# Token table of a routed feed-forward: one float16 value per token, place one-hots laid tile by tile, first 8 entries first

**Trace summary.** The page is one execution under the profiler, slowest core; times in us unless marked ns, Lnnn a source line. Parts: engine busy times, 40 slices in busy tenths (PEclk is TensorE's granted clock), DMA queues, the critical chain, the costliest instruction groups (busy, mean ns, idle before and its releaser), DMA issues.

```text
span 1238.0 us, 26047 instructions
## 1 busy us (share of the span) xinstructions
PE 1003.5 (81%) x7741; PEld 742.3 (60%) x7742; DVE 1031.0 (83%) x2123; ACT 706.8 (57%) x1823; POOL 621.0 (50%) x1098
## 2 busy tenths in 40 slices
PE   7999999999999999998065522207859999999995
PEld 6988888888888888883022311106745555555552
DVE  5999999999999999998989777985436777777773
ACT  3567777777777777788333355101215565555552
POOL 7876666666666666660000000139025666666664
PEclk9999999999999999999577755655558999999997
DMA  5547777776767777766521000000014555555541
GB/s 175 155 141 250 240 237 249 230 250 228 252 226 253 239 241 245 234 205 275 200 69 68 0 0 0 1 0 0 0 50 134 169 168 162 165 168 170 166 153 47
DMA packets 59319, 192.39 MB, mean 155 GB/s; under 512 B 10462, under 2 KB 10462, under 8 KB 59232
## 3 DMA queue, kind: packets, MB, share of 16 engines
q1 hardware_dynamic: 42912, 143.30, 34.5%
q0 software_dynamic: 16320, 47.98, 12.0%
HBM read 103.43 MB, written 93.32 MB: 159 GB/s over the span
## 4 chain that ended last, share of the span: by engine, by line
DVE 48%; PE 28%; issue 12%; POOL 5%; ACT 3%; POOLq 1%; DMA 0%; ACTq 0%; DVEq 0%; SPq 0%
DVE y_pair L735 10%; DVE stats L725 10%; DVE big L746 9%; PE bank L1298 5%; DVE qkv L739 4%; POOL big L480 3%; PE q_banks L1340 2%; PE q_banks L1339 2%; PE q_banks L1341 2%; PE bank L1317 2%; PE bank L1341 2%; PE bank L1340 2%; PE bank L1339 2%; PE bank L1132 2%; DVE mvx L730 2%
## 5 line engine op out<-in xcount | busy, mean ns | idle before, releaser
L1146 PE MATMUL q_banks<-w_hi,y_pair 128*128 128x200 f16 x1024 | 258.3, 252 | 4.6 <-DVE g_lo L759 4.0
L1147 PE MATMUL q_banks<-w_lo,y_pair 128*128 128x200 f16 x1024 | 257.6, 252 | 0.0
L1148 PE MATMUL q_banks<-w_hi,y_pair 128*128 128x200 f16 x1024 | 257.6, 252 | 0.0
L541 ACT ACTIVATE squares<-big,mvx 128x512 f16<-128x512 f32 x256 | 186.3, 729 | 65.8 <-DVE big L746 65.8
L389 POOL TENSOR_SCALAR y<-big,nm,rs 128x512 f32<-128x512 f32 x256 | 194.8, 768 | 14.0
L534 ACT ACTIVATE y_pair<-bank 128x512 f16<-128x512 f32 x256 | 152.9, 597 | 65.0 <-PE bank L1132 65.0
L735 DVE TENSOR_TENSOR y_pair<-bank,y_pair 128x512 f16<-128x512 f32 x256 | 174.7, 682 | 10.5 <-ACT y_pair L534 10.3
L725 DVE BATCH_NORM_STATS2 stats<-big 128x6 f32<-128x512 f32 x256 | 174.8, 684 | 0.0
L1132 PE MATMUL bank<-ident,y 128*128 128x128 f32 x1024 | 155.1, 274 | 1.6 <-POOL y L389 1.3
L1132 PEld LDWEIGHTS bank<-ident,y 128*128 128x128 f32 x1024 | 126.1, 141 | 47.1 <-POOL y L389 3.2
L480 POOL DMA_INDIRECT big<-out_dram,idx_g x104 | 106.6, 1025 | 83.0 <-ACT idx_g L666 50.0
(11 more groups left out here) (259 smaller groups left out, 2554.2 us busy)
## 6 DMA issues: line engine op xcount, KB each, us to landing
big<-in_L_attn_x_dram SPq DMA_DIRECT2D x128, 512.0 KB, 4.4
out_dram<-big SPq DMA_DIRECT2D x128, 512.0 KB, 2.9
big<-in_L_ffn_experts_dram SPq DMA_DIRECT2D x8, 1024.0 KB, 5.2
big<-out_dram,idx_g POOLq DMA_INDIRECT x104, 3.4
out_dram<-big,idx_s POOLq DMA_INDIRECT x100, 2.8
big<-in_L_attn_wo_dram SPq DMA_DIRECT2D x2, 128.0 KB, 2.6
big<-in_L_attn_wq_dram SPq DMA_DIRECT2D x1, 128.0 KB, 2.5
big<-in_L_attn_wk_dram SPq DMA_DIRECT2D x1, 128.0 KB, 2.8
```

Of the source, the lines that this page charges most:

```text
L541: nc.scalar.activation(squares[:, k % 4], xr[:, m % RING, i], ACT.Square, bias=mvx[:, k, 0:1], scale=-1.0, accum_out=ssq1[:, k:k + 1]).the ...
L1146: nc.tensor.matmul(o, y_hi[:, k % 4, f], w_hi[:, c, w], start=c == 0, stop=False)
L1147: nc.tensor.matmul(o, y_hi[:, k % 4, f], w_lo[:, c, w], start=False, stop=False)
L1148: ins = nc.tensor.matmul(o, y_lo[:, k % 4, f], w_hi[:, c, w], start=False, stop=c == CH - 1)
```

**Old kernel.**

| what | value |
|---|---|
| median of 3 runs | 1238.84 us (1238.42 to 1239.02) |
| the profiled execution, its own time | 1239.8 us |
| its span, first to last instruction | 1238.0 us |
| DVE, PE, ACT, POOL busy | 83%, 81%, 57%, 50% of the span |
| mean granted clock of PE | 0.88 |

**Computes.**

```python
x = x + attention(layernorm(x))                      # x: 8 x 4096 x 512
y = layernorm(x)
gates = sinkhorn(einsum('bnd,de->bne', y, gate_w))   # 8 experts, 8 rounds
gate_values, routed_idx = top_k(gates transposed, 512)   # 512 tokens per batch and expert
hard = (gate_values > 0.5)
out_e = einsum('bemi,eio->bemo', y[routed_idx], experts) * gate_values
out = zeros.at[routed_idx].set(out_e)                # a later expert overwrites
x = x + out
```

**Modification.**

- A token's number becomes one float16 value: within its batch, -2048 to -1 or 1 to 2048 (`tok_v`). `oh_w` has 40 columns instead of 80, ACT's scaling (L642) is gone, and so is the scaling in POOL's `oh_t`.
- The batch's part is made afterwards: DVE makes `win_b` (the batch's first token number, 4096 times the batch's index, where `win_list` isn't zero), 7 instructions, and PE sums it by `oh_t` in bank 3, 7 more matmuls.
- `oh_l` and its count `iota_l` have the place as innermost index. ACT writes `lo_x`, each of a half's 16 values of `lo16` repeated 128 times; DVE compares `lo_x` with `iota_l`.
- The lists of even and odd batches go to two PSUM banks (1 and 6). PE makes the tables of earlier batches behind the lists of batches 4 to 7. The loops are written out.
- DVE works out the first 8 columns of the table before the other 288 (`entries`, four instructions each), and ACT copies `idx_g` before it waits for the whole table.

The core of the diff:

```diff
-        tok_a = sb("tok_a", [P, B], F32)
-        tok_b = sb("tok_b", [P, TB], F16)
+        tok_i = sb("tok_i", [P, TB], F16)
+        tok_v = sb("tok_v", [P, TB], F16)
-        iota_l = squares[:, :, :].rearrange("p i e -> p (i e)")[:, 0:P * HT].rearrange("p (l t) -> p l t", l=P)
+        iota_l = squares[:, :, :].rearrange("p i e -> p (i e)")[:, 0:P * HT].rearrange("p (t l) -> p t l", l=P)
-        oh_l = lg16[:, 0:2 * P * HT].rearrange("p (h l t) -> p h l t", h=2, l=P)
-        oh_w = lg16[:, 2 * P * HT:2 * P * HT + 4 * WX * HT].rearrange("p (h q c t) -> p h q c t", h=2, q=2, c=WX)
+        oh_l = lg16[:, 0:2 * P * HT].rearrange("p (h t l) -> p h t l", h=2, l=P)
+        lo_x = gates[:, 0:P * HT].bitcast(F16).rearrange("p (h t l) -> p h t l", h=2, l=P)
+        oh_w = lg16[:, 2 * P * HT:2 * P * HT + 2 * WX * HT].rearrange("p (h c t) -> p h c t", h=2, c=WX)
...
@@ POOL
-                ins = nc.gpsimd.tensor_scalar(oh_t[:, b], iota_t[:, :], dest[:, b:b + 1], scale_s[:, :],
-                                              ALU.is_equal, ALU.mult)
+                ins = nc.gpsimd.tensor_scalar(oh_t[:, b], iota_t[:, :], dest[:, b:b + 1], None, ALU.is_equal)
...
@@ ACT
-            with act.Fori(0, B) as b:
+            def repeat_places(b):
                 for h in range(2):
-                    act.wait_ge(s_eq, b * 2 + h + 1)
-                    act.wait_ge(s_list, b * 2 + h + 1)
-                    nc.scalar.activation(oh_w[:, h, 0], eq_w[:, h], ACT.Copy, scale=tok_a[:, bass.ds(b, 1)]).then_inc(s_ea, 1)
-                act.wait_ge(s_list, b * 2 + 4)
-                nc.scalar.activation(win_list[0:2 * WX, bass.ds(b, 1)], bank[1][0:2 * WX, 0:P], ACT.Copy).then_inc(s_wl, 1)
+                    if b > 0:
+                        act.wait_ge(s_ohl, b * 2 + h - 1)
+                    tiles_h = slice((b * 2 + h) * HT, (b * 2 + h + 1) * HT)
+                    nc.scalar.activation(lo_x[:, h], lo16[:, tiles_h].unsqueeze(2).to_broadcast([P, HT, P]),
+                                         ACT.Copy).then_inc(s_lox, 1)
+            act.wait_ge(s_lo16, 1)
+            repeat_places(0)
+            for b in range(B):
+                if b + 1 < B:
+                    repeat_places(b + 1)
+                act.wait_ge(s_list, b * 2 + 2)
+                nc.scalar.activation(win_list[0:WX, b], bank[1 + 5 * (b % 2)][0:WX, 0:P], ACT.Copy).then_inc(s_wl, 1)
+            act.wait_ge(s_tab8, 1)
+            nc.scalar.activation(idx_g[:, :], table[:, 0:AHEAD], ACT.Copy).then_inc(s_idx, 1)
             act.wait_ge(s_table, 3)
...
@@ DVE
+            def batch_of_windows(b):
+                dve.wait_ge(s_wl, b + 1)
+                V.tensor_scalar(win_b[0:WX, b - 1], win_list[0:WX, b], 0.0, float(b * N), ALU.not_equal, ALU.mult).then_inc(s_wb, 1)
+            for b in range(B):
                 for h in range(2):
-                    V.tensor_tensor(oh_l[:, h], iota_l, lo16[:, tiles_h].unsqueeze(1).to_broadcast([P, P, HT]), ALU.is_equal)
+                    dve.wait_ge(s_lox, b * 2 + h + 1)
+                    V.tensor_tensor(oh_l[:, h], iota_l, lo_x[:, h], ALU.is_equal).then_inc(s_ohl, 1)
...
+                if b > 1:
+                    batch_of_windows(b - 1)
+            batch_of_windows(B - 1)
+            def entries(f):
+                v, e = bank[2][:, f], empty[:, f]
+                chain(V.tensor_scalar(e, v, 0.0, EMPTY, ALU.is_equal, ALU.mult))
+                chain(V.scalar_tensor_tensor(e, v, 0.0, e, ALU.is_lt, ALU.add))
+                chain(V.scalar_tensor_tensor(e, v, N / 2 - 1.0, e, ALU.add, ALU.add))
+                return V.tensor_tensor(table[:, f], bank[3][:, f], e, ALU.add)
             dve.wait_ge(s_tab, 1)
-            chain(V.tensor_scalar(empty[:, :], bank[2][:, 0:TABLE], 0.0, EMPTY + 1.0, ALU.is_equal, ALU.mult))
-            V.scalar_tensor_tensor(table[:, :], bank[2][:, 0:TABLE], -1.0, empty[:, :], ALU.add, ALU.add).then_inc(s_table, 1)
+            entries(slice(0, AHEAD)).then_inc(s_tab8, 1)
+            entries(slice(AHEAD, TABLE)).then_inc(s_table, 1)
...
@@ PE
+            def table_of_batch(b):
+                if b == 0:
+                    pe.wait_ge(s_dest, 1)
+                pe.wait_ge(s_wl, b + 1)
+                ins = nc.tensor.matmul(bank[2][:, 0:TABLE], win_list[0:WX, b], oh_t[0:WX, b], start=b == 0, stop=b == B - 1)
+                if b > 0:
+                    pe.wait_ge(s_wb, b)
+                    ins = nc.tensor.matmul(bank[3][:, 0:TABLE], win_b[0:WX, b - 1], oh_t[0:WX, b], start=b == 1, stop=b == B - 1)
+                return ins
...
-                        ins = nc.tensor.matmul(bank[1][0:2 * WX, 0:P], oh_w[:, h, :, :, t].rearrange("p q c -> p (q c)"),
-                                               oh_l[:, h, :, t], start=h == 0 and t == 0, stop=h == 1 and t == HT - 1)
+                        ins = nc.tensor.matmul(bank[1 + 5 * (b % 2)][0:WX, 0:P], oh_w[:, h, :, t], oh_l[:, h, t],
+                                               start=h == 0 and t == 0, stop=h == 1 and t == HT - 1)
+                for b_done in {4: (0, 1), 5: (2, 3), 6: (4, 5), 7: (6,)}.get(b, ()):
+                    table_of_batch(b_done)
+            table_of_batch(B - 1).then_inc(s_tab, 1)
```

More of the change, by code:

```diff
@@ L664, in row_y @@
                                      scale=rstd[:, i:i + 1]).then_inc(s_fy, 1)
-            nc.scalar.activation(idx_g[:, :], table[:, 0:AHEAD], ACT.Copy).then_inc(s_idx, 1)
             row_sd(0, 0)
@@ L873, in _ @@
             chain(V.tensor_reduce(win_s[:, :], win_f[:, :], AX.X, ALU.add))
[L874 to L875 removed]
+            chain(V.scalar_tensor_tensor(tok_v[:, :], tok_i[:, :], 0.0, tok_i[:, :], ALU.is_ge, ALU.add))
             dve.wait_ge(s_gc, 4)
@@ L1021, in _ @@
+            for b in range(B):
                 for h in range(2):
[L1022 to L1025, removed]
+                    tiles_h = slice((b * 2 + h) * HT, (b * 2 + h + 1) * HT)
+                    if b > 0:
+                        dve.wait_ge(s_list, b * 2 + h - 1)
                     V.tensor_tensor(eq_w[:, h], iota_c[:, :, :], hi16[:, tiles_h].unsqueeze(1).to_broadcast([P, WX, HT]),
@@ L1286, in _ @@
             nc.tensor.matmul(bank[0][:, BX:2 * BX], ones1[:, :], part[:, :], start=True, stop=True).then_inc(s_sum, 1)
-            pe.sem_inc(s_wl, 1)
-            with pe.Fori(0, B) as b:
+            def table_of_batch(b):
+                if b == 0:
+                    pe.wait_ge(s_dest, 1)
                 pe.wait_ge(s_wl, b + 1)
+                ins = nc.tensor.matmul(bank[2][:, 0:TABLE], win_list[0:WX, b], oh_t[0:WX, b], start=b == 0, stop=b == B - 1)
+                if b > 0:
+                    pe.wait_ge(s_wb, b)
+                    ins = nc.tensor.matmul(bank[3][:, 0:TABLE], win_b[0:WX, b - 1], oh_t[0:WX, b], start=b == 1, stop=b == B - 1)
+                return ins
+            for b in range(B):
+                if b == 1:
+                    pe.wait_ge(s_el, 4 * X)
+                if b > 1:
+                    pe.wait_ge(s_wl, b - 1)
                 for h in range(2):
                     pe.wait_ge(s_oh, b * 2 + h + 1)
-                    pe.wait_ge(s_ea, b * 2 + h + 1)
                     for t in range(HT):
-                        ins = nc.tensor.matmul(bank[1][0:2 * WX, 0:P], oh_w[:, h, :, :, t].rearrange("p q c -> p (q c)"),
-                                               oh_l[:, h, :, t], start=h == 0 and t == 0, stop=h == 1 and t == HT - 1)
+                        ins = nc.tensor.matmul(bank[1 + 5 * (b % 2)][0:WX, 0:P], oh_w[:, h, :, t], oh_l[:, h, t],
+                                               start=h == 0 and t == 0, stop=h == 1 and t == HT - 1)
                     ins.then_inc(s_list, 1)
-            pe.wait_ge(s_dest, 1)
-            pe.wait_ge(s_wl, B + 1)
-            for b in range(B):
-                ins = nc.tensor.matmul(bank[2][:, 0:TABLE], win_list[0:2 * WX, b], oh_t[0:2 * WX, b], start=b == 0,
-                                       stop=b == B - 1)
-            ins.then_inc(s_tab, 1)
+                for b_done in {4: (0, 1), 5: (2, 3), 6: (4, 5), 7: (6,)}.get(b, ()):
+                    table_of_batch(b_done)
+            table_of_batch(B - 1).then_inc(s_tab, 1)
             pe.wait_ge(s_table, 3)
```

24 lines of the change are left out of this document (12 added, 12 removed).

**Forecast.** PE with ACT in series bounds the 77 us stretch of the lists, 9.4 us a batch; -31.1 (lists) + 1.0 (tail) - 0.1 (gather) = -30.2 takes the median from 1238.84 to about 1209 us, range 1204 to 1215 (0.48).

**Effect.** Change in run time: -2.6%.

| | before | after |
|---|---|---|
| median | 1238.93 us (1238.42 to 1239.6, 4 runs) | 1207.17 us (1206.04 to 1207.77, 4 runs) |
| the profiled execution, and its span | 1239.8, 1238.0 | 1207.77, 1206.0 |
| places ready (end of the second cast) | 836.25 | 836.65 |
| last list ends | 913.21 | 882.14 |
| table ends | 917.02 | 886.08 |

After is 0.9742 of before (95% interval 0.9725 to 0.9759). The two profiled executions differ by 32.0 us, and the table says where: from the places to the last list 76.96 became 45.49 (-31.5), the rest of the table went from 3.81 to 3.94 (+0.1), table to gather from 1.90 to 1.80 (-0.1), gather to the first row sum from 16.56 to 15.60 (-1.0). The stretch ahead of the places is 0.4 longer.

A forecast was written before the change was run, and what follows sets the result against it.

The forecast's parts named there:

- the end of the lists: Last list on PE: ends at 882.1 against 913.2 before, -31.1 us.
- The lists on PE: List matmuls on PE: 0.115 us each instead of 0.243 with columns side by side; 2.2 us a half.
- rival 1: List matmuls on PE: the weights, still with a step of 16, hold the pitch at 0.16 us or more; chance 0.2.
- ACT and DVE: Stretch of the lists: ACT 1.90 us a repeat, 2.04 a half; DVE 2.05 a half; first half ready at 840.1.
- the hand-overs: Between PE, DVE and ACT, two buffers each: engines needing 2.0 to 2.2 us a half, taken as 2.25.
- Rival 4: ACT's repeat as the new bound of the lists: at 5 us each the kernel takes 1247 us; chance 0.04.
- No stall: PE behind batch 4: lists end about 868.6, POOL's one-hots at some 863, so PE does not wait.
- POOL costs 6.2 us: POOL's work beside DVE in the lists: nine halves, each 0.69 us longer, 6.2 us lost.
- The clock: PE's granted clock in the stretch of the lists: taken as 0.50, which is 1.2 GHz.
- The tail: Last list to finished table: 4.8 us instead of 3.8, +1.0; table to gather 0.1 less.
- Rival 2: POOL beside DVE in the lists: costs its full time, 17.1 us instead of 6.2, kernel 1220; chance 0.14.

The follow-up runs named there:

- both orders: Against the changed kernel: POOL's one-hots ahead of its column work, and the first 8 gathers ahead of the wait for the table; 1202.79 us, 0.9701 of before.

**Why the prediction came out as it did.**

The time (1209 forecast, 1207.17 measured) and the end of the lists (882.1 forecast, 882.14 measured) agree this closely by luck: three steps of the prediction were off, and their errors nearly cancel.

- **The lists on PE: right.** 0.115 us forecast, 0.108 measured at the same clock. The step of the moving columns was the cause of the larger part; rival 1 named a true bound, 0.152 for 80 strided weights, and without their halving 0.108 would not have come. At 1.2 GHz the 40 bind nothing in after. At 2.4 GHz the list matmuls come (1.44 - 0.24) / 15 = 0.080 us apart, with 0.24 for one, while the table's of 296 columns come 0.13 apart (878.10 to 878.49), 0.056 for 128 columns: something other than the moving columns sets the lists' distance there. Half of the 0.152 for 80 weights, 0.076, would fit; no run separates it, and it costs nothing while DVE and ACT set the pace.
- **ACT and DVE: right, the hand-overs too dear.** 1.90 us a repeat, 1.22 a comparison without POOL. Without POOL a half is 1.98 us: the 1.96 to 2.05 that the forecast had for DVE alone, while 2.25 with the hand-overs is 0.27 too much. Rival 4 is out. The first half was ready at 840.67 (forecast 840.1), since the first product ran beside POOL, 1.10 instead of 0.49.
- **"No stall": wrong.** This is the step that failed in kind: "PE's new wait for POOL's one-hots stands behind batch 4. Its lists end at about ... 868.6, POOL at some 863: no stall." The lists ended at 862.4 and POOL at 869.8, so PE stalled for 7.46 us. The 863 was POOL's end in the kernel before, where DVE's waits for PE of 35.3 us left it room. The run with the one-hots first shows that this order made the wait.
- **"POOL costs 6.2 us": half of it, and the place wrong.** I had DVE delayed by 0.69 us in each of nine halves. DVE's first three steps took 2.6, 2.8 and 3.0 us and the next three 2.2 to 2.3, together 3.1 us more than six of 1.98; from 853 on they took 1.93 to 2.05, but for the one across PE's wait. From there POOL paid instead of DVE, and through PE's wait all paid together. That POOL's column work costs some 6 us where it gets through does not confirm the term: those are 14 other instructions than the 15 that the forecast counted.
- **Why the errors cancel.** Forecast were 15 steps of 2.25 and 6.2 of delay, 40.0 us. Measured from the first comparison (838.42) to the last (879.03) are 40.6. The hand-overs were 15 x 0.27 = 4.0 us too dear and POOL's delay 3.1 us; against that stands the step across PE's wait, from 863.30 to 873.12, 9.8 us or 7.8 more than its neighbours, where the forecast had nothing.
- **The clock: not forecast.** I had 0.50 throughout; 0.84 and 0.81 were granted in two windows. In the lists it brings little, since DVE and ACT pace them. But of the row loop's first matmuls only 5 instead of 11 took 0.63 us before the clock rose. They start 0.43 us apart, the later ones 0.22, which saves 1.3 us; less 0.3 for a later first matmul, this is the 1.0 us between the gather and the first row sum that no term had.
- **The tail: a little too dear.** List to table 3.94 us (forecast 4.8): from the list to DVE's first instruction 0.9 (1.4), and DVE's eight 3.0 (3.4: those on 288 columns come 0.56 apart as forecast, the hand-over to them takes only 0.08). The gather 1.80 us after the table (1.8 to 1.9): right, and by the run with the gathers early for the reason given, the order of POOL's queue.
- **Rival 2, full exclusion: right in kind, wrong in who pays.** It had DVE lose the whole of POOL's work. The Trainium skill, "SBUF — State Buffer", section "SBUF: two separate sides", has the shared ports as a lock that the first to start holds for its whole instruction while the other fully blocks. The trace agrees with the blocking (12.71, 20.68 and 11.99 us), and adds that POOL can stand through a whole row of DVE's instructions, some 20 in after, that follow each other without a gap. I read the rule as a price for DVE and did not ask what it does to POOL.

What stays open is when POOL gets through. Up to 853 us DVE showed no idle time either, and yet POOL made three one-hots from 846.5 on, 2.2 to 2.3 us each, while DVE's product took 0.71 instead of 0.48; from 853.13 on it made none. The clock rose about 1 us later, but a higher clock alone is not what shuts POOL out: with the tables last the granted clock was 1.00 from 849 to 850, and POOL still made the one-hot of 2.19 us that starts at 848.97. In this trace and in that of after the long stand begins 0.23 us after DVE's first small instruction on `win_b` does (850.91 and 852.90); no run tests whether that is more than chance. Nor does the order of POOL's queue alone decide it: with the one-hots first no instruction of the column work stood longer than 3.10 us, and with both orders, which differ only behind the column work, two stood for 5.08 and 12.00. In the run with 80 weights, at 1.2 GHz throughout and with DVE waiting for PE, none of POOL's one-hots took over 2.43 us. The runs fit "a DVE without waits can keep POOL out", but none shows what turns one state into the other. A version with POOL's column work on another engine was not tried.

**What to carry to other kernels.**

When a bound falls by half, write down for each engine at what time its neighbours will now ask for its result, by the order of its queue; here three orders on POOL (one-hots, scatters, the read of a count) were worth 7 us and cost a few lines. An engine that becomes gapless can stop another one altogether, as DVE did POOL here for 12 to 20 us, so whatever is needed of the other belongs ahead of that stretch. And a forecast that hits the time is only as good as its steps: look at them in the trace before trusting the next one.

**What was unexpected of the hardware.**

- At 1.2 GHz a matmul of 128 moving float16 columns came 0.108 us after the last with the columns side by side, and 0.234 (40 weights) to 0.237 (80 weights) with a step of 16 values. With the moving columns side by side, 80 weight columns with such a step held it at 0.152; 40 let it come down to 0.108.
- One POOL instruction of 1.0 us alone stood for 12.71 us (20.68 with the tables last) beside DVE instructions with two SBUF inputs and no gap between them, while in other stretches the two took turns and POOL cost DVE 0.2 to 0.6 us an instruction.
- A slower PE can cost almost nothing: with 80 weights each list matmul takes 40% longer at 1.2 GHz, and the program 3 to 4 us (one execution). In that run POOL gets through while DVE waits for PE; that this is the reason is argued from the rows, and no run separates it.
